# Two graph layers with residual norms: weights centred once in stage one, no centring products in the last norm, and the instruction order written out

## What was changed

W1b, W and B are brought to the chip transposed (W, B) and multiplied with the centring matrix once, in stage one, so that the messages and the bias that go into sumT have zero mean over the features; x1, the output of the first norm, has zero mean too. The second norm then takes sumT as it is: its centring products and the rounding of their operands are gone, its squares move from ScalarE to VectorE and read sumT in SBUF, and the final product reads sumT instead of PSUM. The variance products rotate over three PSUM banks. GpSimd makes the rounded copies of the two constant matrices. The order of VectorE and ScalarE is written out from step 0 (a long list, cut here). New code for a two-pass first norm is there but not used (ROWS_TWO_PASS is an empty range).

```diff
+ROWS_TWO_PASS = (8, 7)
 TWO_PASS = (3, 6)
...
-                        pe.matmul(w1b_ps, W1T_sb[:, :], b0_sb[:, :], start=True, stop=True).then_inc(w1b_made, 1)
+                        pe.wait_ge(centre_w_filled, 2)
+                        pe.matmul(small_ps[:, 0, :], W1T_sb[:, :], b0_sb[:, :], start=True, stop=True)
+                        pe.matmul(small_ps[:, 1, :], WT_sb[:, :], centre_w[:, :], start=True, stop=True)
+                        pe.matmul(small_ps[:, 2, :], BT_sb[:, :], centre_w[:, :], start=True,
+                                  stop=True).then_inc(small_made, 1)
...
-            def centre2(u):
-                at_least(pe, out_made, u - 2)
+            def variance2(u):
+                at_least(pe, ln_var2_made, u - 2)
                 if in_two_pass(u):
                     pe.wait_ge(rounded_w_made, 2)
-                    pe.wait_ge(y2_lo_made, u - TWO_PASS[0] + 1)
-                    pe.matmul(yc2_ps[u], centre_r[:, :], y2_hi[u % 2], start=True, stop=False)
-                    pe.matmul(yc2_ps[u], centre_r[:, :], y2_lo[u % 2], start=False, stop=True).then_inc(yc2_made, 1)
-                    return
-                pe.wait_ge(sum_added, added_to(TILES - NB - 1) + u + 1)
-                pe.matmul(yc2_ps[u], centre_w[:, :], sumT[:, unit(u)], start=True, stop=True).then_inc(yc2_made, 1)
...
             last_col_tile(0)
-            centre2(NB - 2)
             variance2(NB - 3)
             last_col_tile(1)
-            variance2(NB - 2)
-            centre2(NB - 1)
-            centre2(NB)
-            variance2(NB - 1)
-            variance2(NB)
+            for u in range(NB - 2, UNITS):
+                variance2(u)
...
-            def square2(u):
-                act.wait_ge(yc2_made, u + 1)
...
-                act.activation(sq[:, u % 2, 0:width(u)], yc2_ps[u], ACT.Square).then_inc(sq2_made, 1)
...
+            def square2(u):
+
+                if u < NB - 1:
+                    dve.wait_ge(sum_added, added_to(TILES - NB + u))
                 else:
+                    dve.wait_ge(sum_added, added_to(LAST - 1) + u - NB + 2)
+                if in_two_pass(u - 2):
+                    dve.wait_ge(sq2_lo_made, u - 2 - TWO_PASS[0] + 1)
+                else:
+                    at_least(dve, var2_made, u - 1)
+                dve.tensor_tensor(sq[:, u % 2, 0:width(u)], sumT[:, unit(u)], sumT[:, unit(u)],
+                                  ALU.mult).then_inc(sq2_made, 1)
...
-                dve.tensor_tensor(sumT[:, unit(u)], yc2_ps[u], rstd[:, u % 2, 0:width(u)],
+                dve.tensor_tensor(sumT[:, unit(u)], sumT[:, unit(u)], rstd[:, u % 2, 0:width(u)],
                                   ALU.mult).then_inc(out_made, 1)
...
+            remainder_of_x0(3)
+            last_fold()
+            split_row_tile(3)
+            remainder_of_x0(5)
             mask(0)
-            last_fold()
-            remainders = [g for g in lo_order]
-
-            for i in range(TAIL):
...
+            remainder_of_x0(7)
+            split_row_tile(5)
+            remainder_of_x0(1)
+            split_row_tile(7)
+            mask(1)
+            mask(2)
...
             add_part(57)
+            square2(0)
+            square2(1)
             add_part(58)
+            square2(2)
             take_square(62)
             add_part(59)
             take_square(63)
-            round_unit(3)
+            square2(3)
             finish(0)
-            remainder_of_unit(3)
+            round_square2(3)
             add_part(60)
+            remainder_of_square2(3)
+            square2(4)
...
```

More of the change, by code:

```diff
@@ L31 @@
 SPLIT_LAST = (1, 3, 4, 5, 7)
[L32 to L36 removed]
+FIRST_PAIR = 6
 BY_TILE = 54
@@ L108, in gnn_kernel @@
     act_groups = [m for m in groups if not on_dve(m)]
[L111 to L129, removed]
     lo_order = list(dict.fromkeys([i % NB for i in split_tiles]))
@@ L155, in in_two_pass, with row_in_two_pass @@
         return TWO_PASS[0] <= u <= TWO_PASS[1]
+    def row_in_two_pass(r):
+        return ROWS_TWO_PASS[0] <= r <= ROWS_TWO_PASS[1]
     shared = [t for t in range(TILES) if t % NB >= KEPT]
@@ L190, in gnn_kernel @@
         x_row = sb("x_row", [P, BW])
-        W_sb = sb("W_sb", [P, P])
-        W1b = sb("W1b", [P, P])
-        B_sb = sb("B_sb", [P, P])
+        small = sb("small", [P, 3, P])
+        W1b, W_sb, B_sb = (small[:, n, :] for n in range(3))
         mean_w = sb("mean_w", [P, P])
         centre_w = sb("centre_w", [P, P])
+        mean_r = sb("mean_r", [P, P], F32R)
+        centre_r = sb("centre_r", [P, P], F32R)
         with ExitStack() as first:
@@ L209, in gnn_kernel @@
             b0_sb = sb("b0_sb", [K, P], F32, first)
+            WT_sb = sb("WT_sb", [P, P], F32, first)
+            BT_sb = sb("BT_sb", [P, P], F32, first)
         if SPLIT:
@@ L216, in gnn_kernel @@
         y = sb("y", [P, BW])
-        sq = sb("sq", [P, 2, BW])
-        rstd = sb("rstd", [P, 2, BW])
+        with ExitStack() as whole:
+            sq = sb("sq", [P, 2, BW], F32, whole)
+            rstd = sb("rstd", [P, 2, BW], F32, whole)
+        sq_rounded = sb("sq_rounded", [P, 2, BW], F32R)
+        rstd_rounded = sb("rstd_rounded", [P, 2, BW], F32R)
         x1T = y
         msg = sb("msg", [P, 2, CH, P])
[L222 to L226, removed]
+        y_hi, y_lo = sq_rounded[:, 1, :], rstd_rounded[:, 1, :]
+        sq_hi, sq_lo = y_hi, y_lo
         sq2_hi = [adj_hi[1][:, s, :] for s in range(2)]
@@ L237, in gnn_kernel @@
         var_ps = psum("var_ps", [P, BW])
-        w1b_ps = acc_ps[:, 1, P:2 * P]
+        small_ps = acc_ps[:, 1, P:4 * P].rearrange("p (n f) -> p n f", f=P)
         msg_ps = var_ps.rearrange("p (c f) -> p c f", f=P)
         shared_ps = [l1_ps[:, 0, :], l1_ps[:, 1, :], acc_ps[:, 0, :]]
-        yc2_banks = [acc_ps[:, 1, :], yc_ps[:, :], kept_ps[:, 0, :]]
-        yc2_ps = [yc2_banks[u % 3][:, 0:width(u)] for u in range(UNITS)]
-        var2_ps = [var_ps[:, 0:width(u)] for u in range(UNITS - 1)] + [shared_ps[bank_of[LAST - 2]][:, 0:HALF_BW]]
+        var2_banks = [var_ps[:, :], acc_ps[:, 1, :], yc_ps[:, :]]
+        var2_ps = [var2_banks[u % 3][:, 0:width(u)] for u in range(UNITS)]
         last_ps = [shared_ps[bank_of[LAST]][:, 0:HALF_BW], kept_ps[:, 1, 0:HALF_BW]]
@@ L257, in gnn_kernel @@
         last_mask_made = sem("last_mask_made")
-        y2_hi_made = sem("y2_hi_made")
-        y2_lo_made = sem("y2_lo_made")
+        y_hi_made = sem("y_hi_made")
+        y_lo_made = sem("y_lo_made")
+        sq_hi_made = sem("sq_hi_made")
+        sq_lo_made = sem("sq_lo_made")
         sq2_hi_made = sem("sq2_hi_made")
@@ L467, in node_bias @@
                 pe.wait_ge(x_row_in, 16 * (r + 1))
-                pe.matmul(acc_ps[:, r % 2, :], W1b[:, :], x_row[:, :], start=False, stop=True).then_inc(acc_done, 1)
+                pe.matmul(acc_ps[:, r % 2, :], W1b, x_row[:, :], start=False, stop=True).then_inc(acc_done, 1)
             def centre(r):
+                if row_in_two_pass(r):
+                    pe.wait_ge(rounded_w_made, 2)
+                    pe.wait_ge(y_lo_made, r - ROWS_TWO_PASS[0] + 1)
+                    pe.matmul(yc_ps[:, :], centre_r[:, :], y_hi[:, :], start=True, stop=False)
+                    pe.matmul(yc_ps[:, :], centre_r[:, :], y_lo[:, :], start=False, stop=True).then_inc(yc_made, 1)
+                    return
                 pe.wait_ge(y_made, r + 1)
-                if r == 0:
-                    pe.wait_ge(centre_w_filled, 2)
                 pe.matmul(yc_ps[:, :], centre_w[:, :], y[:, :], start=True, stop=True).then_inc(yc_made, 1)
             def variance(r):
+                at_least(pe, msg_copied, r)
+                if row_in_two_pass(r):
+                    pe.wait_ge(sq_lo_made, r - ROWS_TWO_PASS[0] + 1)
+                    pe.matmul(var_ps[:, :], mean_r[:, :], sq_hi[:, :], start=True, stop=False)
+                    pe.matmul(var_ps[:, :], mean_r[:, :], sq_lo[:, :], start=False, stop=True).then_inc(var_made, 1)
+                    return
                 pe.wait_ge(sq_made, r + 1)
-                at_least(pe, msg_copied, r)
                 pe.matmul(var_ps[:, :], mean_w[:, :], sq[:, 0, :], start=True, stop=True).then_inc(var_made, 1)
@@ L484, in messages @@
                 for c in range(CH):
-                    mm = pe.matmul(msg_ps[:, c, :], x1T[:, c * P:(c + 1) * P], W_sb[:, :], start=True, stop=True)
+                    mm = pe.matmul(msg_ps[:, c, :], x1T[:, c * P:(c + 1) * P], W_sb, start=True, stop=True)
                 mm.then_inc(msg_made, 1)
@@ L557, in _ @@
                         node_bias(r)
-                if g == 0 and 1 <= r <= NB:
+                if g == 0 and 1 <= r <= NB and not row_in_two_pass(r - 1):
                     centre(r - 1)
@@ L564, in _ @@
                     col_tile(t)
-                if g == 1 and 1 <= r < NB or i == TILES:
+                if g == 0 and 1 <= r <= NB and row_in_two_pass(r - 1):
+                    centre(r - 1)
```

(389 more changed lines are left out.)

52 lines of the change are left out of this document (12 added, 40 removed).

## The program it belongs to

```python
node = h @ W1                                   # h is x
hw = jnp.einsum('nc,kcf->nkf', h, W2)
x0 = jnp.einsum('nk,nkf->nf', node, hw)
x1 = _layernorm(x + relu(adj @ x0 + node @ b))  # over the features
msg = x1 @ W + B
sens = exp(-(1.0 / adj - 1.0) ** 2 / (2.0 * 0.5 * 0.5))
weights = jnp.where(adj < 1.0, sens, 0.0)
return _layernorm(x1 + weights @ msg)

def _layernorm(x, axis=-1, eps=1e-05):
    m = jnp.mean(x, axis=axis, keepdims=True)
    v = jnp.var(x, axis=axis, keepdims=True)
    return (x - m) / jnp.sqrt(v + eps)
```

## Where the time went without the edit

| | |
|---|---|
| median of three runs | 564.06 us (562.02 to 564.41) |
| profiled execution, its own time / its span | 562.98 us / 561.2 us |
| granted TensorE clock, mean over the span | 0.999 |
| TensorE (PE) busy | 553.6 us, 99% |
| ScalarE (ACT) busy | 505.7 us, 90% |
| VectorE (DVE) busy | 487.0 us, 87% |
| GpSimd (POOL) busy | 82.8 us, 15% |
| chain that ended last | PE 78%, ACT 14%, DVE 4%, issue 2%, DMA 1% |
| mask, 128x2048, VectorE (L848) | 2284 ns each |
| remainder of a split row tile, VectorE (L836) | 2292 ns each |

### Profiler output for the unedited kernel

How to read it: one execution, slowest core, us unless ns; L and a number is a source line. 1 busy time by engine, 2 the same in 40 slices (tenths; PEclk the granted TensorE clock), 3 DMA queues, 4 the chain that set the end, 5 groups by cost and what they waited for, 6 DMA issues and landing times.

```text
span 561.2 us, 5226 instructions
## 1 busy us (share of the span) xinstructions
PE 553.6 (99%) x1794; PEld 328.0 (58%) x1794; DVE 487.0 (87%) x545; ACT 505.7 (90%) x457; POOL 82.8 (15%) x74
## 2 busy tenths in 40 slices
PE   8999999999999999999999999999999999999997
PEld 7888888565555555556555555555565556554444
DVE  6677777998977997999799979997999799999686
ACT  5788888799999999999999899989998979999974
POOL 1889999200000000000000000000000000000000
PEclk9999999999999999999999999999999999999999
DMA  5992000499988888888888888888888886850012
GB/s 161 393 425 82 20 1 0 151 363 423 415 315 301 315 301 300 285 328 306 303 319 298 319 301 323 303 322 302 324 304 308 301 312 244 308 196 1 0 56 93
DMA packets 23129, 142.04 MB, mean 253 GB/s; under 512 B 2720, under 2 KB 3264, under 8 KB 6720
## 3 DMA queue, kind: packets, MB, share of 16 engines
q1 hardware_dynamic: 22960, 141.46, 67.3%
q10 hardware_dynamic: 144, 0.26, 0.1%
HBM read 139.62 MB, written 2.10 MB: 253 GB/s over the span
## 4 chain that ended last, share of the span: by engine, by line
PE 78%; ACT 14%; DVE 4%; issue 2%; DMA 1%; SPq 0%
PE l_ps L504 23%; PE acc_ps L462 10%; PE kept_ps L504 9%; PE hw_ps L425 5%; PE hw_ps L431 5%; PE hw_ps L428 5%; PE acc_ps L453 4%; PE acc_ps L452 4%; PE acc_ps L451 4%; ACT wt_pair L635 4%; ACT wt_pair L640 4%; ACT wt_pair L645 3%; PE acc_ps L504 2%; ACT wt_pair L655 2%; DVE wt_pair L854 1%
## 5 line engine op out<-in xcount | busy, mean ns | idle before, releaser
L504 PE MATMUL l_ps<-wt_pair,msg 128*128 128x512 f32 x328 | 147.3, 592 | 0.0
L848 DVE SCALAR_TENSOR_TENSOR wt_pair<-wt_pair 128x2048 f32<-128x2048 f32 x60 | 137.0, 2284 | 6.2 <-DMA wt_pair<-adjT_dram 6.2
L635 ACT ACTIVATE wt_pair<-wt_pair 128x4096 f32<-128x4096 f32 (+1 forms) x33 | 109.0, 3302 | 6.8 <-DVE wt_pair L848 6.8
L640 ACT ACTIVATE wt_pair<-wt_pair 128x4096 f32<-128x4096 f32 (+1 forms) x33 | 109.2, 3309 | 0.9
L504 PEld LDWEIGHTS l_ps<-wt_pair,msg 128*128 128x128 f32 x328 | 61.7, 190 | 70.3 <-issue 68.9
L462 PE MATMUL acc_ps<-rows,x 128*128 128x512 f32 x216 | 96.8, 592 | 0.0
L619 ACT ACTIVATE prods<-hw_ps,node 128x128 f32<-128x128 f32 x256 | 73.0, 373 | 17.1 <-PE hw_ps L431 15.4
L836 DVE TENSOR_TENSOR row_lo<-rows,adj_hi 128x2048 fp32r<-128x2048 f32 x37 | 84.8, 2292 | 1.3
L803 DVE SCALAR_TENSOR_TENSOR part_acc<-hw_ps,node,part_acc 128x128 f32<-128x128 f32 x224 | 60.7, 343 | 19.3 <-PE hw_ps L431 19.3
L451 PE MATMUL acc_ps<-adj_hi,x_hi 128*128 128x512 f32 x148 | 71.5, 483 | 1.3 <-DVE row_lo L836 1.3
L462 PEld LDWEIGHTS acc_ps<-rows,x 128*128 128x128 f32 x216 | 41.0, 190 | 50.1 <-issue 49.8
(11 more groups left out here) (114 smaller groups left out, 549.8 us busy)
## 6 DMA issues: line engine op xcount, KB each, us to landing
rows<-adjT_dram SPq DMA_DIRECT2D x68, 1024.0 KB, 4.9
wt_pair<-adjT_dram SPq DMA_DIRECT2D x60, 1024.0 KB, 4.8
x_in<-xT_dram SPq DMA_DIRECT2D x8, 256.0 KB, 4.4
x_row<-xT_dram SPq DMA_DIRECT2D x8, 256.0 KB, 5.1
outT_dram<-sumT SPq DMA_DIRECT2D x7, 256.0 KB, 2.0
W_in<-W_dram SPq DMA_DIRECT2D x3, 256.0 KB, 4.6
W_in<-W_dram ACTq DMA_DIRECT2D x1, 256.0 KB, 3.7
outT_dram<-sumT SPq DMA_DIRECT2D x2, 128.0 KB, 1.7
```

Source lines behind the costliest of these rows:

```text
L504: mm = pe.matmul(out, msg[:, c % 2, k, :], wt[t][:, k, :], start=(first and k == 0), stop=(last and k == CH - 1))
L635: act.activation(w, w, ACT.Ln, bias=TINY).then_inc(ln_made, 1)
L640: act.activation(w, w, ACT.Exp, scale=-1.0).then_inc(inv_made, 1)
L848: dve.scalar_tensor_tensor(out=w, in0=w, scalar=1.0, in1=w, op0=ALU.is_lt, op1=ALU.mult).then_inc(made, 1)
```

## A guess before measuring

TensorE, busy for 99% of the span, was taken as the bound; 4.4 us for centring and 1.1 at the end, against 0.4 for added products, made 5.1 us less than 564.1: 558.8 us forecast, range 556.6 to 562.6.

## Timing with the edit

Change in run time: -1.2%.

The changed kernel took 555.98 us (median of four runs, 554.36 to 558.22) against 563.11 us for the kernel before, now also over four runs; the ratio is 0.9875, 95% interval 0.9828 to 0.9923. The runs of one kernel fall into two groups some 2 us apart (of 13 of the kernel before, nine took 562.0 to 562.9 us and four 564.3 to 564.5), so a median of few runs can lie in either.

What follows compares the result with a forecast made beforehand.

Steps and rivals of the forecast that it cites:

- The centring products on TensorE: Closing norm: nine centring products leave, three F32 of the first and four of the second make 4.4 us less.
- not quite even: VectorE exchanges four pairs of rounding operations for nine squares, forecast as about even, with ScalarE relieved.
- The very end: After the last addition: a 256-wide square on VectorE lets the last variance product start 1.1 us sooner.
- The two products added in stage one: Stage one: two more 128-wide products, each a quarter of 0.86 us by width, cost 0.4 us.
- The order: Written-out order of VectorE and ScalarE: little expected, perhaps 0.2 us of TensorE's waits.
- The way to a slower kernel: First mask stands behind 7.9 us of VectorE work; TensorE waits for weights near the end: 566.9 us; slower: 0.09.

Runs made afterwards that it cites:

- the second profile of the same kernel: The changed kernel run again with no edit, beside the follow-up kernels: 555.05 us against 562.57 for the kernel before, ratio 0.9874.

## Afterwards

### Why the prediction was right and wrong

The forecast was 558.8 us, in a range from 556.6 to 562.6; measured were 555.98 us. The direction and the saving on TensorE were right. Its price for the new order was far too small, and its price for the very end too large. The time is lower by 7.1 us (ratio 0.9875) for two causes that add up: the centring that left the end, worth 4.9 us when it was changed alone (557.9 us, ratio 0.991), and the new order of VectorE and ScalarE in the first rows, worth 3.3 us when it alone was changed (558.8 us, ratio 0.994). Both are counted on the traces, from the first matmul of the first row tile to the end. Two products added in stage one, ahead of that point, take 0.45 us of it back.

**The centring products on TensorE: forecast 4.4 us, measured 4.45.** Three F32 products of 0.86 us and four rounded pairs of 0.46 us left a stream in which TensorE stands nowhere. The last column tile is worked in two halves. From the start of the first row tile (the first tile of adj @ x0) to that of the last half column tile there were 451.83 us before (552.83 less 101.00) and 444.07 after (548.19 less 104.12); 3.31 of the 7.76 us are the order's, 4.45 remain. The step is right, and so was its premise that VectorE and ScalarE keep up with nine squares moved: TensorE waits for neither while the column tiles run. VectorE's work there was not quite even, as the forecast had it: by their lengths the nine squares take some 5.7 us, the four pairs of roundings that they replace 4.4.

**The very end: forecast 1.1 us, measured 0.4.** The forecast had the last variance product start 1.1 us sooner and took the rest of the path as it was. That product did start sooner, 3.13 us after the last half tile's first matmul in place of 4.19, a gain of 1.06. But from its start to the end of the last product on VectorE there are now 2.63 us instead of 1.99. The chain of waits of the changed kernel shows why (start, duration, what; on ScalarE L655 is the Ln, L660 the Exp):

```profile
550.31 0.25 PE var_ps L522
...
550.58 0.61 ACT rstd L655
...
551.21 0.64 ACT rstd L660
...
551.87 0.70 DVE sumT L1027
...
552.65 0.39 ACT rstd L655
...
553.07 0.42 ACT rstd L660
...
553.52 0.43 DVE sumT L1027
```

and that of the kernel before:

```profile
557.02 0.68 PE acc_ps L541 x2
557.72 0.39 ACT rstd L683
...
558.59 0.42 DVE sumT L945
```

Before, the last Ln waited for its variance product. Now that product is done at 551.99, and the Ln starts at 552.65. Two things hold it, and both end at the same moment. ScalarE works the Ln and Exp of units 6 and 7 first (a unit is a stretch of nodes of the last norm; unit 8 is the last), without a break until 552.56; of these the chain leaves out unit 7's:

```profile
551.74 0.37 ACT L655 ACTIVATE rstd<-acc_ps 128x256 f32<-128x256 f32 x1
...
552.14 0.42 ACT L660 ACTIVATE rstd<-rstd 128x256 f32<-128x256 f32 x1
```

And rstd has two buffers, unit 8 uses that of unit 6, and the code has the Ln wait for the product of unit 6 on VectorE, which ends at 552.57. The path moved from the last variance product to unit 6 and ScalarE's work behind it. A third buffer alone could give back some 0.1 us at most, since ScalarE is busy until then; this is read from the chain, the timeline and the code, and neither a third buffer nor another order of ScalarE was tried.

**The two products added in stage one: forecast 0.4 us, measured 0.45.** The products of stage one come in groups of three passes, 0.68 us from the last of one group to the last of the next. Where the small products stand between, this distance was 1.31 us before (26.00 to 27.31, one product) and 1.76 us after (28.69 to 30.45, three).

**The order: forecast 0.2 us, measured 3.3. This step failed.** The forecast had read TensorE's waits, 1.3 us in two on split tiles and 1.0 us in one on the messages, and then counted "perhaps 0.2 us" of them, without going to the places where they stand. There was nothing behind that figure. Each wait goes back to VectorE's order. For the first split tile, a mask for a later tile stood ahead; for the other, VectorE stood 1.73 us for a factor from ScalarE with two masks behind it that it could have worked meanwhile; for the messages, a square and a mask stood ahead of their copy. The causes of the single waits are read from the traces; that the new order as a whole removes them was tried, with the order alone changed. Where TensorE is never free again, a gap that is closed is never paid back: the 3.3 us that the order gained before the bias of the third row were still 3.3 us at the end.

The waits also cost more than their listed 2.3 us: 0.5 us in place of 0.27 for the first split tile, with 0.2 us at the next two that is in no list, 1.26 in place of 0.99 for the other, and 1.3 in place of 1.03 for the messages. Take the last one. In the kernel before it is listed with 1.03 us; but the next matmul would have started 0.23 us after the one at 205.13, at 205.36, and started at 206.55, 1.19 us late, and the eight that follow take 3.70 us instead of 3.60: 1.3 us. The recorded end of a matmul lies behind the moment when the next could start, so the gap between records is too small. The Trainium skill, Perfetto Trace Analysis, section "Tensor Engine Instruction (MATMUL, LD_WEIGHTS)", says that the profiler estimates a matmul's end from the instruction's size instead of observing it. The trace fits that, with 592 ns on record for a matmul whose next one comes 0.43 us later; no run here shows a true end.

**The way to a slower kernel did not come.** The forecast feared that ScalarE, whose first Ln now stands behind some 7.9 us more of work on VectorE, would hand weights late. That Ln did start later by 7.3 us, counted from the first row tile:

```profile
104.91 1.91 ACT L635 ACTIVATE wt_pair<-wt_pair 128x2048 f32<-128x2048 f32 x1 [2.57 <-DVE wt_pair L848]
```

before, and with the change

```profile
115.35 1.93 ACT L616 ACTIVATE wt_pair<-wt_pair 128x2048 f32<-128x2048 f32 x1 [5.55 <-DVE wt_pair L909]
```

but the first column tile follows thirteen steps behind, and TensorE shows no wait for weights in the whole span.

**Sum.** 4.45 + 0.42 - 0.45 + 3.31 = 7.7 us by the traces, 7.1 by the ratio; the start of the runs, told further below, varies by more than the difference. The kernel before, too, was 1.0 us lower in its median over four runs (563.11) than over the three known before (564.06).

### What to carry to other kernels

On an engine that is busy for 99% of the span, every listed wait is worth its full length or more at the end, unless a later wait takes it back: go to each, see what the releasing engine did or waited for just before, and ask whether that could have come in another order. Compare the distances between like tiles too, since the list here missed 0.2 us. Price products that leave such an engine by the distance from one group to the next, not by their length; it held here to 0.1 us. At the closing chain, a product that comes sooner gains only as much as the engine and the buffer behind it are free sooner: follow both.

### What the runs showed of the hardware

The start of an execution varies by a few microseconds, and the granted clock of the profile does not tell. In the first profile of the changed kernel the three-pass products of stage one came 0.43 us apart up to 12.1 us, and 0.23 us apart after that; in the second profile of the same kernel they came 0.23 us apart almost from the first. By the next group of small products, at 14.80 us in the one and 11.53 in the other, the whole difference of 3.3 us is there.

```profile
9.14 0.63 PE L410 MATMUL hw_ps<-W_hi,x_hi 128*128 128x512 f32 x1
9.57 0.63 PE L413 MATMUL hw_ps<-W_hi,x_lo 128*128 128x512 f32 x1
...
12.75 0.39 PE L410 MATMUL hw_ps<-W_hi,x_hi 128*128 128x512 f32 x1
12.98 0.39 PE L413 MATMUL hw_ps<-W_hi,x_lo 128*128 128x512 f32 x1
```

The spacing of the first two is that of the lower clock level (512 columns in 0.43 us are 1.2 GHz), but the granted clock of that stretch is given as 1.00, so that the clock as the cause is argued from the spacing and not shown (busy time by window; after the engines come the granted clock, the DMA share and GB/s):

```profile
8.00:12.00 4.00, 4.00 (x11) 3.13 (x10) 2.91 (x8) 1.72 (x6) 0.81 (x1) 1.00 0.32 113
```

TensorE had only its eight small warm-up products and the first node products behind it, as in the other profiles. The two profiles of the same kernel reach the first row tile at 104.12 and at 100.86 us. The Trainium skill, TensorE: Matmul & The Clock Gate, section "What's actually happening", says that the array starts throttled and that the number of slow matmuls at the start changes from run to run with the same kernel. The traces agree. On the first, the sixteen 128-wide instructions of the warm-up took 3.5 to 3.8 us in all six profiles, while eight such instructions take 0.89 us later on (198.30 to 199.19 in the kernel before), about half for each. On the second, the changed kernel was slow up to 12.1 us in one profile and hardly in the other. Over the six profiles of all the kernels the first row tile came at 100.03 to 104.12 us, a spread of 4.1 us. A difference of that size is better read from the first row tile on than from a few medians.
